# Expert layers: tile results scattered to their tokens' rows inside the tile loop

### Which function is being tuned?

```python
logits = jnp.einsum('bsd,de->bse', x, gate_w) + gate_b
scores = jax.nn.softmax(logits, axis=-1)
topk_s, topk_i = jax.lax.top_k(scores, K)          # K = 2 of 8 experts
onehot = jax.nn.one_hot(topk_i, n_exp, dtype=scores.dtype)
dispatch = jnp.einsum('bske,bsk->bse', onehot, topk_s)
xf, wf = x.reshape(-1, Dx), dispatch.reshape(-1, n_exp)
out = jnp.zeros_like(xf)
for i in range(n_exp):
    wi = wf[:, i:i + 1]
    h = jax.nn.relu(xf * wi @ w1[i] + b1[i])       # 128 -> 512
    y = h @ w2[i] + b2[i]                          # 512 -> 128
    out = jnp.where(wi > 0, y, out)
...
x = x + _L0_ffn_ref(_layernorm(x), ...)
```

### Which lines change?

Each scattered row carries one more column, the row number of its token in `moe_out` (`ROW` is 129). VectorE keeps the numbers of the two tiles in flight, and GpSimd scatters each tile's results by them inside the loop, 128 rows in each issue. Rows of a tile that hold no token have the number zero, which `max` turns into one of 512 spare rows. Behind the loop SyncE reads `moe_out` in eight plain transfers. The two `moe` layers have a `moe_in` each, both filled with zeros at the start of the kernel. SyncE and VectorE read their offsets (`row_of`, `expert_of`) at the head of a turn, and SyncE loads the next tiles after `ids_kept`. The five VectorE steps that worked out `row_back` are gone.

```diff
-ZERO_DMAS = E * N // (8 * P)
+ROW = P + 1
+SPARE = 2 * R
+ZERO_DMAS = -(-E * N * ROW // (P * 2 * T))
...
     @block.sync
...
         with sp.Fori(0, TILES_MOE // 2) as pair:
             t = pair * 2
+            rows_next = [row_of(t + (u + 2)) for u in range(2)]
             for u in range(2):
-                sp.wait_ge(turned, ONE + t + (u + 1))
-                load(t + (u + 2), u)
+                sp.wait_ge(ids_kept, ONE + pair + 1)
+                load(rows_next[u], u)
+        for u in range(2):
+            sp.wait_ge(stored[u], TILES_MOE // 2 * 32)
+        for b in range(B):
+            sp.dma_start(by_token[:, batch(b)].rearrange("p (n f) -> p n f", n=4),
+                         s.moe_out[SPARE + b * T:SPARE + b * T + T, :].rearrange("(n p) f -> p n f", p=P)).then_inc(gathered[b], 16)
...
     @block.tensor
...
-            pe.wait_ge(gathered[b], 16 * 4)
+            pe.wait_ge(gathered[b], 16)
...
     @block.gpsimd
-        pool.wait_ge(s.zero_rows, 16 * ZERO_DMAS)
+        pool.wait_ge(s.zero_rows, 2 * 16 * ZERO_DMAS)
...
-                pool.indirect_dma_start(out=s.moe_in[:, :], out_offset=bass.IndirectOffsetOnAxis(ap=row[:, i:i + 1], axis=0),
-                                        in_=by_token[:, i * P:(i + 1) * P], in_offset=None).then_inc(scattered, 16)
+                pool.indirect_dma_start(out=moe_in[:, :], out_offset=bass.IndirectOffsetOnAxis(ap=row[:, i:i + 1], axis=0),
+                                        in_=sent[:, i, :], in_offset=None).then_inc(scattered, 16)
         with pool.Fori(0, TILES_MOE // 2) as pair:
             t = pair * 2
+            pool.wait_ge(ids_ready, ONE + pair + 1)
             for u in range(2):
                 pool.wait_ge(out_ready, ONE + t + (u + 1))
-                pool.dma_start(s.moe_out[bass.ds(t * R + u * R, R), :].rearrange("(m p) f -> p m f", p=P),
-                               tile_out[:, u, :].rearrange("p (m f) -> p m f", m=2)).then_inc(stored[u], 16)
+                pool.sem_inc(out_seen, 1)
+                for m in range(2):
+                    pool.indirect_dma_start(out=s.moe_out[:, :], out_offset=bass.IndirectOffsetOnAxis(ap=ids_i[:, u, m:m + 1], axis=0),
+                                            in_=tile_out[:, u, m * P:(m + 1) * P], in_offset=None).then_inc(stored[u], 16)
             for u in range(2):
-                pool.wait_ge(stored[u], pair * 16 + 16)
+                pool.wait_ge(stored[u], pair * 32 + 32)
                 pool.sem_inc(out_free, 1)
-        for u in range(2):
-            pool.wait_ge(stored[u], TILES_MOE // 2 * 16)
-        pool.wait_ge(back_rows, ONE + 1)
-        for i in range(TOK):
-            pool.indirect_dma_start(out=by_token[:, i * P:(i + 1) * P], out_offset=None, in_=s.moe_out[:, :],
-                                    in_offset=bass.IndirectOffsetOnAxis(ap=row_back[:, i:i + 1], axis=0)).then_inc(gathered[i // 4], 16)
...
     @block.vector
...
+        def keep_ids():
+            dve.tensor_copy(ids, tile_in[:, :, :, P]).then_inc(ids_kept, 1)
+        for u in range(2):
+            stage(expert_of(u), u)
         for u in range(2):
             dve.wait_ge(turned, ONE + u + 1)
             dve.tensor_copy(xt[:, u, :], s.bank(u)[:, 0:R]).then_inc(xt_ready, 1)
+        keep_ids()
         with dve.Fori(0, TILES_MOE // 2) as pair:
             t = pair * 2
+            experts_next = [expert_of(t + (u + 2)) for u in range(2)]
...
             for u in range(2):
                 dve.wait_ge(turned, ONE + t + (u + 3))
                 dve.tensor_copy(xt[:, u, :], s.bank(u)[:, 0:R]).then_inc(xt_ready, 1)
+            dve.wait_ge(ids_kept, ONE + pair + 1)
+            dve.wait_ge(out_free, ONE + t)
+            dve.tensor_tensor(ids_i, ids, s.spare_rows.rearrange("p (n m) -> p n m", n=2), ALU.max).then_inc(ids_ready, 1)
+            dve.wait_ge(ids_ready, ONE + pair + 1)
+            keep_ids()
             for u in range(2):
                 dve.wait_ge(down_ready, ONE + t + (u + 1))
-                dve.wait_ge(out_free, ONE + t)
                 dve.tensor_tensor(tile_out[:, u, :].rearrange("p (m f) -> p m f", m=2),
                                   s.bank(6 + u)[:, 0:R].rearrange("p (m f) -> p m f", m=2),
                                   own[:, u, B2:B2 + P].unsqueeze(1).to_broadcast([P, 2, P]), ALU.add).then_inc(out_ready, 1)
                 dve.wait_ge(out_ready, ONE + t + (u + 1))
-                stage(t + (u + 2), u)
+                stage(experts_next[u], u)
...
+        s.moe_in = [nc.dram_tensor(f"moe_in{n}", (E * N, ROW), F32, kind="Internal").ap() for n in range(2)]
+        s.moe_out = nc.dram_tensor("moe_out", (SPARE + N, P), F32, kind="Internal").ap()
```

More of the change, by code:

```diff
@@ L1916, in moe_layer @@
     tokens_turned, tokens_scaled, rows_ready = sem("tokens_turned"), sem("tokens_scaled"), sem("rows_ready")
-    tiles_known, sources_known, back_rows, out_free = sem("tiles_known"), sem("sources_known"), sem("back_rows"), sem("out_free")
+    tiles_known, sources_known, out_free = sem("tiles_known"), sem("sources_known"), sem("out_free")
+    numbered, ids_kept, ids_ready, out_seen = sem("numbered"), sem("ids_kept"), sem("ids_ready"), sem("out_seen")
     loaded = (sem("loaded0"), sem("loaded1"))
@@ L1933, in moe_layer @@
     own = f32(2 * EXPERT).rearrange("p (n c) -> p n c", n=2)
-    tile_in = f32(2 * R).rearrange("p (n r) -> p n r", n=2)
+    tile_in = f32(2 * 2 * ROW).rearrange("p (n m f) -> p n m f", n=2, m=2)
     xt = f32(2 * R).rearrange("p (n r) -> p n r", n=2)
@@ L1937, in moe_layer @@
     tile_out = f32(2 * R).rearrange("p (n r) -> p n r", n=2)
+    sent = f32(TOK * ROW).rearrange("p (i f) -> p i f", f=ROW)
     by_token = s.rs
+    ids, ids_i = f32(4).rearrange("p (n m) -> p n m", n=2), f32(4).bitcast(I32).rearrange("p (n m) -> p n m", n=2)
     tile_e = lambda a: a.rearrange("p (i e) -> p i e", e=E)
@@ L1948, in moe_layer @@
     best, weight, row_f = f32(TP), f32(TOK), f32(TOK)
-    row, row_back = f32(TOK).bitcast(I32), f32(TOK).bitcast(I32)
-    ones_e, base, carry, count, tiles, tiles_upto, first_row = (f32(E) for _ in range(7))
+    row = f32(TOK).bitcast(I32)
+    ones_e, base, carry, count, tiles, tiles_upto = (f32(E) for _ in range(6))
     filled = f32(E * MOST)
@@ L1954, in moe_layer @@
     owner, source = f32(TILES).bitcast(I32), f32(TILES).bitcast(I32)
-    t_all = tile_e(f32(TOK * E))
-    adjust, row_all = f32(E), f32(TOK)
+    moe_in = s.moe_in[done // B // 2]
     assert at[0] <= s.work.shape[1]
@@ L1979, in _, with row_of, load @@
         sp.wait_ge(scattered, 16 * TOK)
[L1981 to L1984, removed]
+        def row_of(tile):
+            return sp.value_load(source[0:1, bass.ds(tile, 1)], min_val=0, max_val=E * N - R)
+        def load(at_row, u):
+            sp.dma_start(tile_in[:, u, :, :], moe_in[bass.ds(at_row, R), :].rearrange("(m p) f -> p m f", p=P)).then_inc(loaded[u], 16)
         for u in range(2):
-            load(u, u)
+            load(row_of(u), u)
         with sp.Fori(0, TILES_MOE // 2) as pair:
             t = pair * 2
+            rows_next = [row_of(t + (u + 2)) for u in range(2)]
             for u in range(2):
-                sp.wait_ge(turned, ONE + t + (u + 1))
-                load(t + (u + 2), u)
+                sp.wait_ge(ids_kept, ONE + pair + 1)
[5 more added lines that the diff above has]
+                         s.moe_out[SPARE + b * T:SPARE + b * T + T, :].rearrange("(n p) f -> p n f", p=P)).then_inc(gathered[b], 16)
     @block.tensor
@@ L2063, in turn @@
             for m in range(2):
-                mm = pe.transpose(s.bank(u)[:, m * P:(m + 1) * P], tile_in[:, u, m * P:(m + 1) * P], s.ident)
+                mm = pe.transpose(s.bank(u)[:, m * P:(m + 1) * P], tile_in[:, u, m, 0:P], s.ident)
             mm.then_inc(turned, 1)
@@ L2103, in _ @@
     def _(pool):
-        pool.wait_ge(s.zero_rows, 16 * ZERO_DMAS)
+        pool.wait_ge(s.zero_rows, 2 * 16 * ZERO_DMAS)
         for p in range(PAIRS):
             pool.wait_ge(rows_ready, ONE + p + 1)
+            if p == 0:
+                pool.wait_ge(numbered, ONE + 1)
             for i in range(p * TP, (p + 1) * TP):
                 pool.wait_ge(tokens_scaled, ONE + i // 4 + 1)
-                pool.indirect_dma_start(out=s.moe_in[:, :], out_offset=bass.IndirectOffsetOnAxis(ap=row[:, i:i + 1], axis=0),
-                                        in_=by_token[:, i * P:(i + 1) * P], in_offset=None).then_inc(scattered, 16)
+                pool.indirect_dma_start(out=moe_in[:, :], out_offset=bass.IndirectOffsetOnAxis(ap=row[:, i:i + 1], axis=0),
+                                        in_=sent[:, i, :], in_offset=None).then_inc(scattered, 16)
         with pool.Fori(0, TILES_MOE // 2) as pair:
             t = pair * 2
+            pool.wait_ge(ids_ready, ONE + pair + 1)
             for u in range(2):
                 pool.wait_ge(out_ready, ONE + t + (u + 1))
```

(41 more changed lines are left out.)

### Where does the old version spend its time?

One profiled execution on the slowest core, in us unless ns is written; L12 is line 12 of the kernel. 1 busy time (PEld: TensorE's weight loads), 2 busy tenths in 40 slices (PEclk: granted clock), 3 DMA queues, 4 the chain that ended last, 5 costly groups with the idle time before them and its releaser, 6 DMA issues. The chain is left out here.

```text
span 2183.8 us, 64436 instructions
## 1 busy us (share of the span) xinstructions
PE 1751.8 (80%) x26892; PEld 1043.2 (48%) x26892; DVE 1490.3 (68%) x2755; ACT 981.5 (45%) x1689; POOL 883.1 (40%) x888
## 2 busy tenths in 40 slices
PE   5999999986494479888998899889873962789986
PEld 1222222224384247766776677667643851334332
DVE  3888888855553288878878788877535541487874
ACT  3788888772010244444444444444220210565653
POOL 1444444412425175556555555655205234021210
PEclk8899999996797679999999999999985985999998
DMA  5800000002121000000000000000021111000000
GB/s 187 249 1 2 1 2 2 1 1 102 53 65 51 15 6 18 18 18 13 21 21 9 18 18 18 13 18 18 18 91 52 61 54 28 0 0 5 10 10 15
DMA packets 71611, 71.14 MB, mean 33 GB/s; under 512 B 9520, under 2 KB 65968, under 8 KB 70832
## 3 DMA queue, kind: packets, MB, share of 16 engines
q1 hardware_dynamic: 64944, 52.59, 7.9%
q0 software_dynamic: 6400, 14.69, 2.2%
HBM read 27.40 MB, written 29.36 MB: 26 GB/s over the span
## 5 line engine op out<-in xcount | busy, mean ns | idle before, releaser
L1055 DVE TENSOR_REDUCE work<-psum 128x1 f32<-128x512 f32 x512 | 325.7, 685 | 66.4 <-PE psum L893 54.0
L986 ACT ACTIVATE work<-psum 128x512 f32<-128x512 f32 x512 | 277.7, 596 | 90.3 <-PE psum L904 78.6
L893 PE MATMUL psum<-work 32*128 32x512 bf16 x1024 | 197.6, 396 | 12.8 <-POOL work L835 6.0
L904 PE MATMUL psum<-work 32*128 32x512 bf16 x1024 | 199.6, 384 | 8.7 <-ACT work L986 8.6
L1518 ACT ACTIVATE work<-psum 128x512 f32<-128x512 f32 x128 | 76.6, 598 | 254.3 <-PE psum L1277 254.2
L1628 POOL TENSOR_TENSOR work<-work,w 128x512 f32<-128x512 f32 x128 | 140.0, 1094 | 120.6 <-DVE work L1707 113.2
L1277 PE MATMUL psum<-xn,w 128*128 128x256 f32 x512 | 151.7, 421 | 34.0 <-DVE work L1711 24.3
L1638 POOL TENSOR_TENSOR work<-work 64x512 f32<-64x512 f32 x128 | 162.5, 1270 | 24.7 <-PE psum L1299 16.7
L916 PE MATMUL psum<-work 128*32 128x512 f32 x1024 | 138.1, 612 | 4.9 <-ACT work L986 4.9
L893 PEld LDWEIGHTS psum<-work 32*128 32x128 bf16 x1024 | 44.9, 92 | 191.5 <-DVE work L1055 114.8
L2163 ACT ACTIVATE work<-psum,work 128x256 f32<-128x256 f32 x96 | 40.3, 471 | 213.4 <-PE psum L2078 213.4
(11 more groups left out here) (334 smaller groups left out, 3958.0 us busy)
## 6 DMA issues: line engine op xcount, KB each, us to landing
moe_in<-sq SPq DMA_DIRECT2D x32, 512.0 KB, 6.7
sq<-work SPq DMA_DIRECT2D x320, 32.0 KB
work<-expert_w SPq DMA_DIRECT2D x2, 4624.0 KB, 14.4
work<-moe_in SPq DMA_DIRECT2D x52, 128.0 KB, 2.1
moe_out<-work POOLq DMA_DIRECT2D x48, 128.0 KB, 2.6
w<-weights SPq DMA_DIRECT2D x1, 3422.0 KB, 11.5
x<-x_in SPq DMA_DIRECT2D x1, 2048.0 KB, 8.3
out<-x SPq DMA_DIRECT2D x8, 256.0 KB, 2.0
```

The costliest lines, as they stand in the source:

```text
L893: mm = pe.matmul(bank_of("max", n), qop[rows(r), Q % QBUF, part, qt * P:(qt + 1) * P], kop[rows(r), Q // KV % 2, part, :], start=part == 0 ...
L904: mm = pe.matmul(bank_of("exp", n), kop[rows(r), Q // KV % 2, part, kt * P:(kt + 1) * P], qop[rows(r), Q % QBUF, part, :], start=part == 0 ...
L986: act.activation(E[:, kt % 2, r, :], bank_of("exp", n), ACT.Exp).then_inc(exped, 1)
L1055: dve.tensor_reduce(mx[:, Q % 2, qt, r:r + 1], bank_of("max", n), AX.X, ALU.max).then_inc(maxed, 1)
```

### What were the times without the change?

| of the kernel before | |
|---|---|
| median time | 2173.2 us |
| profiled execution: time, its span | 2185.48 us, 2183.8 us |
| busy: PE, DVE, ACT, POOL | 80%, 68%, 45%, 40% |
| scatter to `moe_in`, L2109 | 64 issues, mean 985 ns |
| store of a tile to `moe_out`, L2115 | 48 issues, mean 1041 ns, 2.6 us to landing |
| gather by token, L2124 | 64 issues, median 944 ns, 683.9 to 1828.4 us, 2.5 us to landing |
| load of a tile, L1983 (128 KB) | 52 issues, 2.1 us to landing |
| zero fill of `moe_in`, L2451 (512 KB) | 32 issues, 6.7 us to landing |
| granted PE clock, 584 to 684 us (tile loop), 684 to 727 us (tail) | 0.99, 0.50 |
| DMA share in the same two stretches | 0.20, 0.19 |

### Faster or slower?

The edit saved 3.5% of the run time.

| | before | after |
|---|---|---|
| median time | 2172.95 us (4 runs, 2171.49 to 2176.93) | 2097.36 us (4 runs, 2095.58 to 2101.47) |
| profiled execution: time, its span | 2185.48 us, 2183.8 us | 2098.09 us, 2096.2 us |
| ratio | | 0.9652, 95% interval 0.9633 to 0.9671 |

The kernel is 75.6 us faster, 3.5%. The two spans differ by 87.6 us, which is more than the change gives: the profiled execution of before lies 12.5 us above the median of its kernel. Most of that stands in the `infini` layer, which the change leaves alone: 866.3 us before, 857.3 after. So the gain is read from the stretches that the change touches, not from the spans.

What follows compares the result with a forecast made beforehand. It took each expert layer's tile loop and tail as lying in the chain, since every layer ends with a barrier. Sum: 2173.2 less 61 (tails) less 9 (loops) = 2103 us, range 2086 to 2120.

Steps and rivals of the forecast that it cites:

- The tail: Behind each expert layer's tile loop: 46.9 us would fall to 16.5, giving 30 us a layer, 61 in both.
- The first block: In the tail: first plain rows read back some 2.8 us after the last scatter lands, 7 us behind the last result.
- the landing: In the tail: each scatter lands 2.2 us after its start, the last about 4.2 us after the last result.
- the transfer: In the tail: SyncE's read of the first block takes some 2.8 us, estimated from the 2.1 us of tile loads.
- The transposes: End of the tail: 1.11 us each at half clock, pacing the rest at about 1.2, so 8.4 + 1.1 us.
- GpSimd's chain in the loop: Tile loop: wake, four scatter issues, landing and release to next result take 7.4 us, 7.9 with 0.5 added, inside the turn.
- stretched issues: Tile loop: 0.5 us added to GpSimd's chain, as one issue beside VectorE's expert copies had taken 1487 ns.
- the early reads of the expert's offset: Tile loop: takes 0.86 us from between result and copy; gain bounded by TensorE's 0.64 us idle.
- the loop term: Tile loops of both layers: turn falls from 8.37 to 8.0 us, 9 us over 24 turns.
- VectorE's reads at the head of the turn: Tile loop: standing ahead of VectorE's half of h, they may cost some of the early reads' gain; no separate size.
- The doubled zero fill: Start of the kernel: runs beside the first layer, long before its waiter; counted as nothing.
- The rival: Tile loop: scatters land one behind another, 11.5 us a turn, +75 us over 24 turns, 2187 us; chance of slower 0.04.

### Why was the prediction right?

Forecast was 2103 us, 2086 to 2120, faster; measured 2097.36. **The main cause is that GpSimd's 32 indirect gathers, one every 1.25 us in a row of their own behind the tile loop, are gone from the tail of each expert layer.** With them alone put back, the kernel took 2171.6 us against 2172.95 before: 74.2 of the 75.6 us gone. (The traces put the gathers and what they hold up at 68.7 us in the kernel before, 62.9 + 5.8; put behind the scatters they cost 9 us more.) The two loops gave 13.2 us beside it, because VectorE now reads the offset of an expert's weights at the head of a turn and no longer between a result and the copy of the next weights: with these reads put back where they were, the loops took 12.1 us more.

- **The tail, forecast -61 us for both layers: measured -62.9.** The path held, two terms did not, and their errors are of opposite sign. The first block was forecast 7.0 us behind the last result and came after 8.1: the landing (2.3 for 2.2) and the transfer (2.5 for 2.8) were right, but the last scatter was issued 3.3 us behind the result for 2.0, as GpSimd was later to start and had to issue behind results that now stand closer together (1.4 us apart in place of 2.0). The transposes took 6.8 us for 8.4 + 1.1. The 1.11 us of a group of four, read at half clock, were the time of a group alone, from start to end, and the forecast took them for the pace of groups in a row. In a row they come faster at the same clock: with plain stores in place of the scatters six groups took 5.38 us at half clock, 0.90 each. The rise of the clock in the tail (granted 0.50 from 684 to 688 us, 0.77 from 688 to 692) gave about 1 us more, as the same six groups took 4.42 us.
- **What the forecast left out: GpSimd's drain ahead of the barrier.** It counted no difference at the barrier. Before, the barrier waited 3.8 us for GpSimd after the last add; now the drain ends ahead of the last add. That is 5.8 us over both layers, and with the gathers put back it came back as 5.3 and 5.6.
- **GpSimd's chain in the loop, forecast 7.9 us a turn: measured 7.82 and 7.98, but by other parts.** The forecast had 0.25 us from result to scatter; it is 0.8 (651.13 to 651.93). It added 0.5 for stretched issues; it is 0.1 to 0.3 (one issue of 1.09 or 1.25 us beside a copy). It had 0.92 us from the release to the end of the next result; it is 0.73 (658.40 to 659.13). That the errors nearly cancel is luck.
- **The step that missed: the early reads of the expert's offset. "TensorE sat idle 0.64 us for that copy, which bounds the gain", and from it 9 us for the loops.** They gave 13.2. On the kernel before, these reads alone, moved to the head of the turn, took the turns to 7.62 us, from 8.36 to 8.64 us (8.47 on average): 0.85 us, and not at most 0.64. The forecast had taken its turn from one of the short ones, 8.37. The longer ones, 8.64, are those in which VectorE's second copy of weights met GpSimd's store and took 1.02 us in place of 0.76, and with early reads it never did: that is 0.1 of the 0.2 us on average. The other 0.1 is open; the ends of matmuls are modelled in the profile, so an idle time next to them is not exact. The scatters then take back 3.0 us of the 9.6 in each loop (89.0 us with them, 86.0 with plain stores in their place). So the loop term was mis-sized by 4 us: TensorE did wait for the late reads, but that wait did not bound the gain.
- **That VectorE's reads at the head of the turn might cost some of `h`: they don't.** With these reads and plain stores the turn is 7.62 us, and no idle time of TensorE is recorded in it.
- **The doubled zero fill, forecast nothing: nothing is seen.** It ended at about 130 us, 400 us ahead of the scatter that waits for it. The four kernels with the doubled fill reached the end of the first layer at 496.0 us (gathers put back), 496.1 (plain stores in place of the scatters), 498.7 (early reads undone) and 498.7 (the kernel after), before at 496.8. So the 1.9 us by which the kernel after was later are not of the fill. The last section sets them beside the clock.
- **The rival, scatters landing one behind another at 2187 us,** didn't come: they were issued 1.26 to 1.56 us apart and landed 2.2 us after their start, overlapped.

Two sentences of the Trainium skill bear on this. "DMA: Bandwidth & Descriptors", section "Anatomy of one DMA — SWDGE (gpsimd) path", gives about 2.0 us plus bytes / 436e3 us for a DMA issued from GpSimd; for 64 KB that is an estimate of 2.15 us, and this trace agrees with 2.2 from issue to landing. "SBUF — State Buffer", section "SBUF: two separate sides", says that GpSimd can't write its descriptors while VectorE runs an fp32 copy within SBUF in its two-port mode; the traces agree: the scatter issued beside the copy took 1.09 or 1.25 us and the others 0.96, and a plain store 1098 ns (median) in the kernel before, beside the copies, and 712 with early reads and plain stores, where it starts only 0.1 to 0.2 us before the copy ends. In the kernel before it was in some turns the copy that was held up instead, 1.02 us for 0.76.

### What carries over to other kernels?

A row of indirect gathers behind a loop costs its issues, here 1.25 us for each 128 rows of 512 bytes, whether the rows lie in order or not: scatter from inside the loop, where another engine sets the pace, and bring the rows back with plain transfers. Count GpSimd's chain from result to release (wake, issues, landing, release) against the turn of the limiting engine; it costs no time in the loop until it is the longer one, and a second gain in the loop can make it so, as 0.3 us of 0.85 a turn was lost here. When GpSimd issues last in a stage that ends in a barrier, look at its drain too: it went on 7 us beyond the last issue. When taking the pace of a row of short matmuls from a trace, take it from groups that follow one another, not from the length of a group alone.

### What did the runs show of the hardware beyond that?

The drain was 22.2 us long with 32 gathers at the end of the layer, 6.6 us after four scatters, and ended some 6 to 9 us behind GpSimd's last issue: 7.3 in the kernel before, 8.1 in the kernel after (680.61 to 688.7), 9.2 with the gathers put back, and 6.4 with plain stores in place of the scatters, where that issue is no indirect one. What GpSimd does in these microseconds no run shows.

The shorter tail doesn't spare the next layer a slow start. Stretches of the same work, the norm at the head of `infini`, in the kernel before and in the kernel after (busy us with instructions of PE, PEld, DVE, ACT and POOL, then the granted clock, DMA share, GB/s):

```profile
736.00:764.00 28.00, 18.29 (x38) 8.00 (x37) 12.66 (x19) 14.89 (x17) 0.00 (x0) 0.80 0.01 1
```

```profile
698.00:726.00 28.00, 18.45 (x32) 7.16 (x31) 12.66 (x19) 14.99 (x16) 0.00 (x0) 0.74 0.00 1
```

The clock moved between its two levels, 2.4 and 1.2 GHz, at other moments relative to the work, and the after side was granted the lower level for more of it; its first `infini` operation on VectorE (L1706) comes 31.2 us after the layer's start, before 29.1. It is not the short tail that does it: with the early reads undone and with plain stores in place of the scatters, where the tails are as short, it comes after 28.4 and 29.1 us. The same happens at the start of the kernel. Here are the stretches from 40 to 60 and from 60 to 80 us, of the kernel after and then of the kernel with plain stores, whose code is the same there:

```profile
40.00:60.00 20.00, 16.24 (x60) 3.60 (x60) 14.23 (x24) 2.53 (x4) 10.66 (x15) 0.54 0.79 324
60.00:80.00 20.00, 18.57 (x120) 4.46 (x120) 14.92 (x25) 11.20 (x21) 7.90 (x11) 0.74 1.02 417
```

```profile
40.00:60.00 20.00, 17.66 (x66) 5.09 (x66) 16.35 (x27) 2.53 (x4) 10.61 (x14) 0.50 0.91 369
60.00:80.00 20.00, 18.43 (x142) 4.32 (x141) 15.48 (x27) 14.21 (x27) 9.06 (x12) 0.84 1.03 417
```

TensorE has done 60 matmuls in one and 66 in the other in the first stretch, where the kernel after is behind although its clock is not the lower one; from 20 to 40 us it had been granted 0.86, the other 0.90. In the second it has done 120 and 142, at 0.74 and 0.84. That the clock is the whole cause is not shown, as no run sets it. But 2 to 4 us between two kernels in layers that they share says nothing of the change.

The zero fill moves faster than before, with packets of 4096 bytes, as each partition writes one long run, in place of 512: 417 GB/s from 60 to 80 us for 284 GB/s before. Twice the bytes so took about 80 us for 60.
